# A two-layer perceiver kernel: the batch loops of the cross-attention written out, and the order of work changed in the stages behind it

## The edit

It does the following:

- The loops over batches 0 to 2 (on GpSimd 0 to 3) are written out on all engines.
- Self-attention: VectorE's calls of batches 1 to 3 stand in another order, with `spread_inverse` behind `pT2_copies`; ScalarE copies `r_copy(2)` ahead of `exp_half(3, 1)`.
- Experts of layer 0: the four additions of beta on GpSimd go one each to experts 4 to 7, instead of all four to expert 4.
- Mix: rows are turned into banks 4 to 7 and summed in banks 0 to 3; the product with `mix_rows` comes first for all four rows.
- Layer 1: `lead_up` and `rest_up` of the first two pieces come ahead of the linear attention's squares and of `rest_x`.
- The end: the bias products stand ahead of the last scatter, which now signals row by row.

```diff
@@ -46,7 +46,7 @@
 PIECES = SH1 * FC1
-RANK_AT, ENTER_AT, DVE_FROM = 2, 6, 7
+RANK_AT, ENTER_AT, DVE_FROM, BETA_FROM = 2, 6, 7, 4
 PAIRS = (T * TOP1 // P + E1 + 1) // 2
@@ -350,9 +350,9 @@
-        XT_BANK = [(0, 1, 2, 3), (0, 1, 2, 3), (4, 5, 6, 7), (0, 1, 2, 3), (0, 1, 2, 3), (0, 1, 3, 4)]
+        XT_BANK = [(0, 1, 2, 3), (0, 1, 2, 3), (4, 5, 6, 7), (4, 5, 6, 7), (4, 5, 6, 7), (0, 1, 3, 4)]
         XT_SPLIT = {0: 1, 2: 2, 4: 3, 5: 4}
-        XT_SECOND = {0: 4, 2: 1, 4: 4, 5: 5}
+        XT_SECOND = {0: 4, 2: 1, 4: 0, 5: 5}
@@ -405,7 +405,7 @@
-            with sp.Fori(0, B - 1) as b:
+            for b in range(B - 1):
                 for n in range(2, NH + 2):
@@ -537,7 +537,7 @@
             nc.gpsimd.tensor_tensor(wv_lo[:, :, :], wv, wv_hi[:, :, :].bitcast(F32), ALU.subtract).then_inc(wv_split, 1)
-            with pool.Fori(0, B) as b:
+            for b in range(B):
                 for n in range(NH):
@@ -599,11 +599,12 @@
                     .then_inc(h_split, 1)
-                if e == 4:
+                if e == BETA_FROM:
                     pool.wait_ge(affine_loaded, 32)
                     pool.wait_ge(xn_ready, 3 * B)
-                    for t in range(B):
-                        nc.gpsimd.tensor_tensor(x[:, t, :], x[:, t, :], beta, ALU.add).then_inc(beta_added, 1)
+                if 0 <= e - BETA_FROM < B:
+                    t = e - BETA_FROM
+                    nc.gpsimd.tensor_tensor(x[:, t, :], x[:, t, :], beta, ALU.add).then_inc(beta_added, 1)
                 if e + 1 < E0:
@@ -642,10 +643,10 @@
+            rest_up(0)
+            rest_up(1)
             rest_x(B, x1_hi, x1_lo)
-            rest_up(0)
             rest_down(0)
-            rest_up(1)
             for n in range(PIECES):
@@ -809,7 +810,7 @@
                 keys(0, n)
-            with act.Fori(0, B - 1) as b:
+            for b in range(B - 1):
                 batch(b, False)
@@ -865,8 +866,8 @@
             pT2_copies(2)
+            r_copy(2)
             exp_half(3, 1)
-            r_copy(2)
             pT2_copies(3)
@@ -942,6 +943,12 @@
+            def lead_up(n):
+
+                e, f = divmod(n, FC1)
+                act.wait_ge(m1_loaded[e], 16)
+                nc.scalar.activation(u1_hi[:, n % 2, :, :], m1[e][:, :, P * f:P * f + P], ACT.Copy).then_inc(up_hi_ready, 1)
+
@@ -952,6 +959,8 @@
+            lead_up(0)
+            lead_up(1)
             square(0)
@@ -978,12 +987,6 @@
-            def lead_up(n):
-
-                e, f = divmod(n, FC1)
-                act.wait_ge(m1_loaded[e], 16)
-                nc.scalar.activation(u1_hi[:, n % 2, :, :], m1[e][:, :, P * f:P * f + P], ACT.Copy).then_inc(up_hi_ready, 1)
-
@@ -993,9 +996,7 @@
             lead_x(5, B - 1, x1_hi)
-            lead_up(0)
             lead_down(0)
-            lead_up(1)
             act.wait_ge(centred, 2)
@@ -1251,7 +1252,7 @@
                 keys(0, n)
-            with dve.Fori(0, B - 1) as b:
+            for b in range(B - 1):
                 batch(b, False)
@@ -1353,22 +1354,22 @@
             oT_scaled(0)
-            spread_inverse(1)
             masked_half(2, 0)
             pT2_copies(1)
+            spread_inverse(1)
             masked_half(2, 1)
...
             oT_scaled(1)
+            masked_half(3, 0)
+            pT2_copies(2)
             spread_inverse(2)
-            masked_half(3, 0)
+            masked_half(3, 1)
             dve.wait_ge(x_biased, 2 * B)
             out_added(0)
-            pT2_copies(2)
-            masked_half(3, 1)
+            out_added(1)
+            pT2_copies(3)
+            spread_inverse(3)
             oT_scaled(2)
-            out_added(1)
-            spread_inverse(3)
-            pT2_copies(3)
             nc.vector.tensor_copy(tile_of, ident[0:B, 0:B].unsqueeze(2).to_broadcast([B, B, P])).then_inc(mean_ready, 1)
@@ -1465,7 +1466,7 @@
             for t in range(B):
-                add_row(t, mix_ready, 4 + t)
+                add_row(t, mix_ready, t)
                 if t >= 1:
@@ -1835,7 +1836,7 @@
             pe.wait_ge(wv_split, 1)
-            with pe.Fori(0, B - 1) as b:
+            for b in range(B - 1):
                 batch(b, False)
@@ -2035,11 +2036,14 @@
             for t in range(B):
+                mm(ps[:, t, :], tile_of[:, t, :], mix_rows, 0, KC + 1)
+            for t in range(B):
+                pe.wait_ge(y0_added, B * E0 + t + 1)
                 turn_xn(3, t)
...
                 for k in range(KC):
-                    mm(ps[:, 4 + t, :], xnT[:, k, S * t:S * t + S], wm[:, k, :], k, KC + 1)
-                mm(ps[:, 4 + t, :], tile_of[:, t, :], mix_rows, KC, KC + 1).then_inc(mix_ready, 1)
+                    ins = mm(ps[:, t, :], xnT[:, k, S * t:S * t + S], wm[:, k, :], 1 + k, KC + 1)
+                ins.then_inc(mix_ready, 1)
@@ -2156,13 +2160,17 @@
-            def scatter(s, n):
+            def scatter(s, n, final=False):
...
                     for part in (y_hi, y_lo):
-                        ins = nc.tensor.matmul(ps[:, 4 + t, :], put[:, s, S * t:S * t + S], part[:, :], start=False, stop=False)
-                ins.then_inc(scattered, 1)
+                        ins = nc.tensor.matmul(ps[:, 4 + t, :], put[:, s, S * t:S * t + S], part[:, :], start=False,
+                                               stop=final and part is y_lo)
+                    if final:
+                        ins.then_inc(sum_ready, 1)
+                if not final:
+                    ins.then_inc(scattered, 1)
@@ -2210,11 +2218,9 @@
             down(0, last + 1)
-            scatter(0, 2)
-
             for t in range(B):
-                nc.tensor.matmul(ps[:, 4 + t, :], gatesT[:, S * t:S * t + S], b2_1[:, :], start=False, stop=True)\
-                    .then_inc(sum_ready, 1)
+                nc.tensor.matmul(ps[:, 4 + t, :], gatesT[:, S * t:S * t + S], b2_1[:, :], start=False, stop=False)
+            scatter(0, 2, True)
...
 # ---- launch: one core; the host only lays the inputs out ----
```

## The computation

```python
x = x + xattn0(layernorm(x), ctx)       # 16 heads over 2048 keys, W_q/W_k/W_v/W_o
x = x + attn0(layernorm(x))             # rotary causal self-attention, 16 heads
x = x + ffn0(layernorm(x))              # 16 experts of 128, routed; then a layernorm with gamma, beta
x = x + mix1(layernorm(x), ctx)         # x @ W1.T + mean(ctx) @ W2.T + b
x = x + gla1(layernorm(x))              # gated linear attention, rms norm, Wo
x = x + ffn1(layernorm(x))              # 2 shared pieces + 15 routed experts of 1024, top 3
```

## The kernel as it stood

| what | value |
|---|---|
| time, median of 3 | 1392.25 us |
| the profiled execution, its own time | 1396.76 us |
| its span | 1395.0 us |
| busy: TensorE, VectorE, ScalarE, GpSimd | 96%, 57%, 48%, 27% |
| granted TensorE clock, mean | 0.983 |
| granted clock at 700:800, 800:900, 900:950, 950:980 us | 0.98, 0.91, 0.90, 0.94 |
| chain that ended last: TensorE, VectorE, "issue" | 78%, 7%, 7% |
| TensorE waits for `u_lo` at 1038.02 us (L629) | 2.03 us |
| last four bias products (L2216), from 1388.22 us | 3.60 us |

### Profiler output for the unedited kernel

The page is one execution under the profiler, slowest core; times in us unless marked ns, Lnnn a source line. Parts: engine busy times, 40 slices in busy tenths (PEclk is TensorE's granted clock), DMA queues, the critical chain, the costliest instruction groups (busy, mean ns, idle before and its releaser), DMA issues.

```text
span 1395.0 us, 27120 instructions
## 1 busy us (share of the span) xinstructions
PE 1333.7 (96%) x10566; PEld 1085.5 (78%) x10566; DVE 797.3 (57%) x1728; ACT 671.2 (48%) x1171; POOL 378.9 (27%) x278
## 2 busy tenths in 40 slices
PE   7999999999999999999899799989999999999998
PEld 4989889798888979898644457844568789999996
DVE  3684656747666477746658654575744343543545
ACT  4363552736446373644515634422244455665663
POOL 3403213131230413122232047720037720000021
PEclk9999999999999999999999979989999999999999
DMA  6212112121220202112221121120095379999993
GB/s 236 80 32 63 45 63 76 34 75 56 69 76 17 91 32 92 47 47 95 111 105 65 62 120 61 61 96 25 0 347 37 116 264 352 356 375 352 357 371 124
DMA packets 36560, 177.35 MB, mean 127 GB/s; under 512 B 8993, under 2 KB 9169, under 8 KB 28130
## 3 DMA queue, kind: packets, MB, share of 16 engines
q1 hardware_dynamic: 33506, 167.64, 34.2%
q0 software_dynamic: 2944, 8.17, 1.7%
HBM read 161.59 MB, written 14.20 MB: 126 GB/s over the span
## 4 chain that ended last, share of the span: by engine, by line
PE 78%; DVE 7%; issue 7%; ACT 3%; POOL 3%; DMA 1%; DVEq 0%; POOLq 0%; ACTq 0%
PE ps L1695 28%; PE ps L1662 21%; PE ps L1711 9%; PE ps L1787 6%; PE ps L1720 4%; PE ps L1769 4%; PE ps L1756 3%; DVE arena L1176 1%; ACT arena L836 1%; PE ps L1670 1%; POOL arena L692 1%; DVE dU_lo L1619 1%; DVE mx L1176 1%; PE ps L2137 1%; DVE stats L1083 0%
## 5 line engine op out<-in xcount | busy, mean ns | idle before, releaser
L544 POOL TENSOR_TENSOR c_lo<-xn,c_hi 128x1024 fp32r<-128x1024 f32 x64 | 157.0, 2455 | 466.8 <-ACT c_hi L739 466.8
L1662 PE MATMUL ps<-arena 128*128 128x128 f32 (+4 forms) x1680 | 214.5, 298 | 4.8 <-DVE arena L1294 2.7
L1662 PEld LDWEIGHTS ps<-arena 128*128 128x128 f32 (+3 forms) x1680 | 175.4, 179 | 37.7 <-issue 24.2
L1695 PE MATMUL ps<-wv_hi,c_hi 128*128 128x256 f32 x512 | 149.1, 291 | 5.5 <-issue 5.5
L1695 PE MATMUL ps<-wv_lo,c_hi 128*128 128x256 f32 x512 | 145.9, 285 | 0.0
L1695 PE MATMUL ps<-wv_hi,c_lo 128*128 128x256 f32 x512 | 145.7, 285 | 0.0
L1139 DVE SCALAR_TENSOR_TENSOR kt_lo<-ps,b_k,kt_hi 128x256 fp32r<-128x256 f32 x128 | 56.1, 480 | 141.7 <-ACT kt_hi L747 141.7
L1176 DVE CUSTOM_DVE_ANT_0 arena<-ps,arena,mx 128x512 f32<-128x512 f32 x192 | 134.5, 748 | 3.4 <-issue 3.4
L1787 PE MATMUL ps<-ident,arena 128*128 128x128 f32 x1024 | 132.2, 279 | 4.3 <-ACT x L763 3.0
L1619 DVE TENSOR_TENSOR dU_lo<-arena,dU_hi 128x1024 fp32r<-128x1024 f32 x76 | 88.0, 1221 | 83.6 <-ACT dU_hi L1032 83.6
L756 ACT ACTIVATE arena<-arena,negm 128x2048 f32<-128x2048 f32 x64 | 128.2, 2007 | 12.0 <-DVE negm L1186 12.0
(11 more groups left out here) (295 smaller groups left out, 2601.0 us busy)
## 6 DMA issues: line engine op xcount, KB each, us to landing
arena<-in_m SPq DMA_DIRECT2D x42, 2048.0 KB, 8.1
xn<-in_ctx SPq DMA_DIRECT2D x64, 512.0 KB, 3.5
arena<-in_w SPq DMA_DIRECT2D x8, 1024.0 KB, 7.0
y_rows<-arena SPq DMA_DIRECT2D x1, 7680.0 KB, 36.1
arena<-in_mask SPq DMA_DIRECT2D x4, 1024.0 KB, 5.1
y_rows<-arena SPq DMA_DIRECT2D x16, 256.0 KB, 7.8
arena<-in_wqkv SPq DMA_DIRECT2D x1, 3072.0 KB, 12.9
x<-in_x SPq DMA_DIRECT2D x8, 256.0 KB, 3.4
```

What stands on the lines that cost most here:

```text
L544: nc.gpsimd.tensor_tensor(c_lo[:, n % 2, :, :], cx[n % 2], c_hi[:, n % 2, :, :].bitcast(F32), ALU.subtract)\
L1662: return nc.tensor.matmul(out, lhsT, rhs, start=(k == 0), stop=(k == n - 1))
L1695: ins = nc.tensor.matmul(out, x_(k), y_(k), start=start and k == 0 and i == 0, stop=stop and k == chunks - 1 and i == 2)
```

## On the chip

The edit saved 1.5% of the run time.

| | before | changed |
|---|---|---|
| time, median | 1391.49 us (4 runs) | 1371.26 us (1367.25 to 1372.75, 4 runs) |
| ratio, 95% interval | | 0.9848 (0.9823 to 0.9873) |
| span of the profiled execution, granted clock | 1395.0 us, 0.983 | 1368.4 us, 0.985 |

What follows compares the result with a forecast made beforehand. TensorE, busy for 96% of the span, was taken to bound the kernel. The terms 8 + 4 + 2 + 4 + 1.5 + 1 = 20.5 us gave 1372 us, taken as 1373, with a range of 1365 to 1382.

Steps and rivals of the forecast that it cites:

- The loops: Batch loops: written out, TensorE's issue gaps of 2.70 and 2.78 us and the slow stretch behind the first go; 8 us.
- The strongest way to the other side: Batches: fetching three times the code makes TensorE wait some 5 us per batch, giving about 1395 us; slower had chance 0.03.
- Self-attention: Self-attention: copying the turned weights at once saves about 3 us of a 3.50 us wait, smaller waits 1 more; 4 us.
- Beta: Layer 0 experts: one addition per expert fits GpSimd's idle time, removing TensorE's 2.15 us wait for the low part; 2 us.
- The mix: Mix: four products of 1.12 us move into TensorE's idle 4.00 us; 4 us, perhaps 1 more from the clock.
- The early parts of layer 1: Layer 1: its early parts take about 1.5 us of a 2.03 us wait.
- the end: Kernel end: the bias products, 3.60 us, move in part into an idle 1.56 us; 1 us.
- The discount of about 1 us: Whole kernel: 1373 us taken instead of the summed 1372, as some saving will be caught by the next wait.

## Review

### Why the prediction was right

The forecast was 1373 us, between 1365 and 1382, as a sum of six savings of 20.5 us in all. The kernel took 1371.26 us, 20.2 us less than before, and in a second timing 25.1 us less. **The main cause of the gain is that the batch loops are written out**: with the loops put back on all engines the changed kernel took 1377.8 us instead of 1370.4, and 8.1 us more by the span times the granted clock, of some 20 us by either measure. Next is the mix, 5.4 us with the clock taken out. Self-attention, beta, the early parts of layer 1 and the end were not put back one by one; their sizes below are read from the profiled executions of the kernel before and after, called the two traces.

- *The loops, forecast 8 us (two gaps of 2.70 and 2.78 us, and 3 us of work at half clock behind the first).* The gaps and the slow stretch went, and putting the loops back cost 8 us. In none of the three traces with the batches fully written out did TensorE fall to half clock in batches 0 to 2; in four of the five with a loop it did, each time at or right behind a gap or wait of TensorE at a pass back. But the account left a part out. TensorE's score products waited 24 times in the looped batches for VectorE's masked maximum, 5.0 us in all; 0.8 us are left. With the loop put back on VectorE alone these waits came back, with it on TensorE alone or on all but VectorE they did not: VectorE computes the targets of its waits from the loop variable with operations of 40 ns, and where TensorE waits for the result this makes its maximum start later (0.30 instead of 0.05 us after the scores). In the two traces the batches gained 12.8 us, 2.6 of them at half clock. That the undone loops cost only 8 is in part the clock: with them back the slow stretch cost 1.5 us.
- *What ends a pass back.* At a taken branch TensorE's sequencer stood 3.7 and 3.8 us, at the last one, not taken, 0.08 us; a load of 16 KB of instructions was issued 0.95 us after each taken one began. The taken branches of the ten times shorter loop in layer 1 took 0.21 us. The Trainium skill says in "Runtime: NRT & Kernel Launch", section "Instruction fetch mechanics", that a taken branch whose target isn't in the window of fetched pages has to wait for a load of it. The trace agrees: 2.3 to 2.8 us of idle TensorE at each taken one, none at the one not taken.
- *The costs of the loops don't add.* With the loop on VectorE alone the kernel took 1382.2 us, more than with all loops (1377.8) and far more than with it on TensorE alone (1372.5). VectorE alone on its pass back is late for TensorE, which waited 2.50 us at each of the two passes. About half of the lateness is the pass back itself; the other half is that GpSimd, which did not pause, started its subtraction first, and VectorE's conversion of the mask then took 2.67 and 2.95 us instead of 1.22. Where all pause together, TensorE's gap hides VectorE's and the conversion takes 1.22 us.
- *The strongest way to the other side (three times the code would have to be fetched, some 5 us per batch).* The 5 us came from no trace, and nothing of it happened: the written-out kernel loaded 101 packets of instructions, the looped one 110, and TensorE had no gap on issue in the batches.
- *Self-attention, forecast 4 us.* The two traces give 5.7: 3.0 at the wait of 3.50 us, which is 0.51, 1.9 at the smaller ones in front of it, and the rest behind it, where the kernel before ran at half clock for 3.4 us and the changed one did not.
- *Beta, forecast 2 us:* 2.3, the wait of 2.15 us is gone. GpSimd's addition of 1.30 us fits between two low parts, ahead of which four in a row took 5.07.
- *The mix, forecast 4 us and perhaps 1 from the clock.* At equal clock 5.4 us by the span times the clock and 4.8 by the traces. The products of 1.12 us left the chain and filled the idle 4.00 us; VectorE's normalisations did not catch it. With the mix put back the median was 1372.1 us, only 1.7 us above the changed kernel's median of nine executions, as those four executions had a clock of 0.989 or 0.990.
- *The early parts of layer 1, forecast 1.5 us, and the end, 1 us.* The two traces give 1.9 at the matmul that had waited, of which 1.1 are left 25 us later, and 0.6 at the end: the last matmul comes 1.1 us earlier, but what follows it takes 0.5 us longer. Both terms were somewhat too large.

The terms add up to 20.5 us and the lead in the two traces to 26.6. These are one draw: the profiled execution of before lies 5 us above its median. The traces have 4.8 us more than the forecast in the batches, 1.7 in self-attention, 0.5 at beta and 2.6 in the mix, while 2.7 us were lost in the linear attention, where more half clock fell in the changed kernel's profiled execution, and 0.8 us are missing at the two last terms. That the sum and the medians agree within 0.3 us is in part luck: without its 3 us for the clock the sum is 17.5 us, against 20.1 by the span times the clock, and the score products' waits, some 4 us, were not in it. The discount of about 1 us for waits that come next was not a measured thing.

What stays open: why the clock falls in one execution and not in the next, and the single sizes of self-attention, beta, the early parts and the end, of which none was undone alone. Nor did a run move GpSimd's subtraction by itself: that it slows VectorE's conversion is read from the order of the two in 32 cases.

### What to carry to other kernels

A hardware loop around a long body costs more than the visible gap at its pass back: every engine computes the targets of its waits, and in a chain of two engines, each waiting for the other many times, that shows as many short waits with an ordinary releaser (here 24 of 0.2 us); compare looped and written-out iterations of the same work in the list of waits. If a loop is written out, do it on all engines that talk to each other, since one that still pauses can be late for the rest: VectorE's loop alone cost more than all five together. And where the clock moves the time of an execution by 5 us, compare span times clock beside the medians, and don't read a sum from one trace of each kernel.

### What the runs showed of the hardware that was not expected

- A compare-and-branch that is not taken took 83 ns on TensorE's sequencer; a taken one 3.3 to 3.8 us over a body this long (3672 records of TensorE), and 0.21 to 0.25 us over one of 382. VectorE idled 2.85 and 2.57 us at the passes back of its own loop, where without it it waited 1.55 us for TensorE.
- VectorE's conversion of the mask (128x2048) took 1.22 us in the 30 cases where it started ahead of GpSimd's subtraction of 128x1024, and 2.67 and 2.95 us in the two where it started 0.83 and 0.55 us behind it. The subtraction in turn took 2.41 us where it was first and 2.89 to 2.96 us where it was not.
- The time at half clock differed between executions of one kernel. The two profiled ones of the changed kernel had it in the same five places of the work, two of them with another length, and one had 6.8 us more near 1354 us. Granted clock 0.982 to 0.991 and 1363.4 to 1374.7 us for the changed kernel, with span times clock between 1346.9 and 1353.1 us.
